# The setup of a two-block AdaLN kernel: a small first group of tables before the first segment, the rest of the setup inside the second turn

## The diff under test

The tables are loaded in two groups with a semaphore each. The first holds c, the first segment of x, the modulation weights of the first block (now in the weight ring), part of the constants, the columns and the projection weights. Behind it TensorE makes only the first norm's shift and scale columns, and each engine enters turn -2 by its own waits; `started` and `seg_open` no longer hold the turns. All else of the setup stands in two functions named `late_setup` in turn -1: that of TensorE comes behind the transposes of that turn's norm, that of VectorE behind the substitution. The gates are computed on four partitions, one for each batch, stored to DRAM, and spread to all partitions by four DMAs.

```diff
@@ -522,35 +524,47 @@
         h_d = nc.dram_tensor("h_d", (E1 * REGION + T1, D), F32, kind="Internal").ap()
         y_d = nc.dram_tensor("y_d", (TILES1 * T1, D), F32, kind="Internal").ap()
         x_d = nc.dram_tensor("x_d", (NSEG, P, B, D), F32, kind="Internal").ap()
+        g_d = nc.dram_tensor("g_d", (B, 2, 2, D), F32, kind="Internal").ap()

         x_seg = ins["x"].rearrange("b (s p) d -> s p b d", p=SEG)
         out_seg = out.rearrange("b (s p) d -> s p b d", p=SEG)
         block = ctx.enter_context(nc.Block())

-        TABLES = [(w_qkv, "w_qkv"), (w_beta, "w_beta"), (w_o, "w_o"), (w_router, "w_router"), (w_in, "w_in"),
-                  (w_out, "w_out"), (w_emb, "w_emb"),
-                  (cols, "cols"), (c_cols, "c_cols")]
-
-        wmod = [arena[:, 12288 + i * KC * 1536:12288 + (i + 1) * KC * 1536].rearrange("p (k n) -> p k n", k=KC)
-                for i in range(2)]
-
-
-        masks = arena[:, 9216:9216 + LEVELS * 64]
+        EARLY_TABLES = [(c_cols, "c_cols"), (cols, "cols"), (w_qkv, "w_qkv"), (w_beta, "w_beta")]
+        TABLES = [(w_o, "w_o"), (w_router, "w_router"), (w_in, "w_in"), (w_out, "w_out"), (w_emb, "w_emb")]
+        NEARLY = 16 * (len(EARLY_TABLES) + 2)
+        NTAB = 16 * (len(TABLES) + 2 + P // ROW_TILE + KC + HG * B)
+
+
+        flat_ring = ring[:, :, :].rearrange("p s c -> p (s c)")
+        wmod = [[flat_ring[:, k * 1536:(k + 1) * 1536] for k in range(KC)],
+                [arena[:, at_:at_ + 1536] for at_ in (11264, 18528)]]
+        g_rows = ring[0:B, 3, :].rearrange("b (a g d) -> b a g d", a=2, g=2)
+        half_rows = ring[0:B, 4, 0:2 * D]
+
+
+        masks = arena[:, 8704:8704 + LEVELS * 64]
         apart = arena[:, 4608:4608 + P].bitcast(I32)
         counting = arena[:, 5120:5120 + TILES1].bitcast(I32)

         @block.sync
         def _(sp):
+            sp.dma_start(c_cols[:], ins["c_cols"]).then_inc(early_in.handle, 16)
+            sp.dma_start(X_next, x_seg[0:1].rearrange("a p b d -> (a p) b d")).then_inc(*up16(x_next_in))
+            sp.dma_start(ring[:, 0:3, :].rearrange("p s c -> p (s c)").rearrange("p (k n) -> p k n", k=KC),
+                         ins["wmod"][0]).then_inc(early_in.handle, 16)
+            m0, m1 = CONSTS["masks"][0], CONSTS["sel"][0]
+            sp.dma_start(consts[:, 0:m0], ins["consts"][:, 0:m0]).then_inc(early_in.handle, 16)
+            for t, name in EARLY_TABLES[1:]:
+                sp.dma_start(t[:], ins[name]).then_inc(early_in.handle, 16)
             for t, name in TABLES:
                 sp.dma_start(t[:], ins[name]).then_inc(tables_in.handle, 16)
             sp.dma_start(rows[:, :], ins["rows"].partition_broadcast(P)).then_inc(tables_in.handle, 16)
-            m0, m1 = CONSTS["masks"][0], CONSTS["sel"][0]
-            sp.dma_start(consts[:, 0:m0], ins["consts"][:, 0:m0]).then_inc(tables_in.handle, 16)
             for r in range(0, P, ROW_TILE):
                 sp.dma_start(consts[r:r + E0, m0:], ins["consts"][0:E0, m1:]).then_inc(tables_in.handle, 16)
             sp.dma_start(masks, ins["consts"][:, m0:m1]).then_inc(tables_in.handle, 16)
-            for i in range(2):
-                sp.dma_start(wmod[i], ins["wmod"][i]).then_inc(tables_in.handle, 16)
+            for k in range(KC):
+                sp.dma_start(wmod[1][k], ins["wmod"][1, :, k]).then_inc(tables_in.handle, 16)
             for g in range(HG):
                 for b in range(B):
                     sp.dma_start(H3[:, g, b, 1:3], ins["h0"][:, g]).then_inc(tables_in.handle, 16)
...
@@ -560,16 +574,12 @@
                     return s.handle, s.base(seg) + k


-                if seg == PRE:
-                    sp.wait_ge(started.handle, 4)
-                    sp.sem_inc(seg_open.handle, 1)
                 def load_next():

                     sp.dma_start(X_next, x_seg[seg + 2:seg + 3].rearrange("a p b d -> (a p) b d")).then_inc(*up16(x_next_in))

-                if pre and not rest:
-                    if nxt:
-                        sp.wait_ge(pre_tr.handle, pre_tr.base(seg - 1) + KC)
+                if pre and nxt and not rest:
+                    sp.wait_ge(pre_tr.handle, pre_tr.base(seg - 1) + KC)
                     load_next()

                 def load(n):
...
@@ -621,6 +631,13 @@
                         src = u_d[c // 2, :, c % 2].rearrange("g s t -> s g t")
                         sp.dma_start(NA[CH * c:CH * c + CH, 0].rearrange("p h b t -> p (h b) t"), src)\
                             .then_inc(*up16(u_in))
+                if seg == -1:
+                    sp.wait_ge(gate_rows_ok.handle, 1)
+                    sp.dma_start(g_d, g_rows).then_inc(gate_rows_out.handle, 16)
+                    sp.wait_ge(gate_rows_out.handle, 16)
+                    for a in range(2):
+                        for g in range(2):
+                            sp.dma_start(gates[:, a, g], g_d[:, a, g].partition_broadcast(P)).then_inc(gates_in.handle, 16)
                 if pre and rest:
                     sp.wait_ge(*at(q_ready, 1))
                     load_next()
...
@@ -701,13 +718,9 @@
         def _(act):
             me = "act"

-            NTAB = 16 * (len(TABLES) + 5 + P // ROW_TILE + HG * B)
-            act.wait_ge(tables_in.handle, NTAB)
+            act.wait_ge(early_in.handle, NEARLY)
             act.activation(silu_c[:, :, :, :].rearrange("p a k b -> p (a k b)"),
                            c_cols[:, :, :, :].rearrange("p a k b -> p (a k b)"), ACT.Silu).then_inc(silu_done.handle, 1)
-            act.wait_ge(emb_sum.handle, 1)
-            act.activation(emb_rnorm[:, :], bank[1][:, 0:E1], ACT.Sqrt).then_inc(emb_root.handle, 1)
-            act.wait_ge(emb_root.handle, 1)
             act.sem_inc(started.handle, 1)

             def turn(seg, rest, nxt, pre):
...
@@ -720,7 +733,7 @@
                     act.wait_ge(s.handle, s.count)

                 if seg == PRE:
-                    act.wait_ge(seg_open.handle, 1)
+                    act.wait_ge(mod_first.handle, 2)

                 def norm_root(n):
                     act.wait_ge(*at(ln_var_ok, n + 1))
...
@@ -998,6 +1011,9 @@
                     act.wait_ge(*at(pre_var, 1))
                     act.activation(ln_std[:, :], ln_var[:, :], ACT.Sqrt).then_inc(*up(pre_root, me))
                     next_columns()
+                    if nxt:
+                        act.wait_ge(emb_sum.handle, 1)
+                        act.activation(emb_rnorm[:, :], bank[5][:, 0:E1], ACT.Sqrt).then_inc(emb_root.handle, 1)

                 if pre:
                     take_projection(0, 0)
...
@@ -1100,58 +1115,64 @@

             once(dve.memset(past[:, :, :, :], 0.0))
             once(dve.memset(S0[:, :, :, :], 0.0))
-            dve.wait_ge(tables_in.handle, NTAB)
-            once(dve.tensor_scalar(H3[:, :, :, 0].rearrange("p g b e -> p (g b) e"),
-                                   H3[:, :, :, 2].rearrange("p g b e -> p (g b) e"), -1.0, None, ALU.mult))
-            esq = arena[:, 4096:4096 + KC * E1].rearrange("p (k e) -> p k e", k=KC)
-            dve.tensor_tensor(esq, w_emb[:, :, :], w_emb[:, :, :], ALU.mult).then_inc(emb_sq.handle, 1)
-            dve.wait_ge(silu_done.handle, 1)
-            c_wide = arena[:, 0:2 * KC * B * P].rearrange("p (a j) -> p a j", j=P)
-            once(dve.memset(c_wide, 1.0))
-            dve.tensor_tensor(c_wide, c_wide, silu_c[:, :, :, :].rearrange("p a k b -> p (a k b)").unsqueeze(2)
-                              .to_broadcast([P, 2 * KC * B, P]), ALU.mult).then_inc(emb_sq.handle, 1)
-
-            dve.wait_ge(mod_cols.handle, 1)
-            once(dve.tensor_copy(shift_scale[:, :, :, :, :].rearrange("p a w k b -> p (a w k b)"), bank[0][:, 0:64]))
-            for blk in range(2):
-                for w in (1, 3):
-                    v = shift_scale[:, blk, w].rearrange("p k b -> p (k b)")
-                    once(dve.tensor_scalar(v, v, 1.0, None, ALU.add))
-            dve.wait_ge(emb_root.handle, 1)
-            once(dve.tensor_scalar(emb_rnorm[:, :], emb_rnorm[:, :], 1e-8, None, ALU.add))
-            once(dve.reciprocal(emb_rnorm[:, :], emb_rnorm[:, :]))
-            dve.sem_inc(mod_cols.handle, 1)
-
-            half_t = arena[:, 8192:8192 + 512]
-            for i in range(8):
-                g = gates[:, i // 4, (i // 2) % 2, 2 * (i % 2):2 * (i % 2) + 2].rearrange("p b d -> p (b d)")
-                dve.wait_ge(mod_rows.handle, i + 1)
-                once(dve.tensor_scalar(half_t, bank[i][:, :], 0.0, 2.0, ALU.is_ge, ALU.mult))
-                once(dve.tensor_scalar(g, bank[i][:, :], -1.0, 0.25, ALU.mult, ALU.max))
-                once(dve.tensor_tensor(g, g, bank[i][:, :], ALU.max))
-                once(dve.scalar_tensor_tensor(g, half_t, -1.0, g, ALU.add, ALU.mult))
-            for n in range(NCH):
-                blk = slice(BLK * n, BLK * n + BLK)
-                once(dve.tensor_copy(near_masks[blk, 0:BLK], ident[blk, blk]))
-                once(dve.tensor_copy(near_masks[blk, BLK:].rearrange("p (l j) -> p l j", l=INNER),
```

(151 more changed lines are left out.)

## The computation

```python
mod = (_silu(L0_c) @ L0_wmod).reshape(L0_c.shape[0], 6, 1, -1)
sa, ca, ga, sb, cb, gb = (mod[:, 0], mod[:, 1], mod[:, 2], mod[:, 3], mod[:, 4], mod[:, 5])
ga = (2 * (ga >= 0) - 1) * jnp.maximum(jnp.abs(ga), 0.25)
gb = (2 * (gb >= 0) - 1) * jnp.maximum(jnp.abs(gb), 0.25)
h = _layernorm(x, axis=-1) * (1 + ca) + sa
x = x + ga * _L0_attn_ref(h, ...)     # q, k, v with a short convolution, then the delta rule over time
h = _layernorm(x, axis=-1) * (1 + cb) + sb
x = x + gb * _L0_ffn_ref(h, ...)      # 2 shared and 16 routed experts, top 2
# the same with L1_c, L1_wmod: sa, ca, ga, sb, cb, gb
x = x + ga * _L1_attn_ref(h, ...)     # complex linear recurrence over time
...
x = x + gb * _L1_ffn_ref(h, ...)      # 8 experts, top 2 by cosine with the embeddings
return x
```

## Baseline

| what | value |
|---|---|
| time, median of 3 runs (lowest to highest) | 3429.49 us (3412.36 to 3441.58) |
| the profiled execution: time / span | 3430.47 us / 3428.6 us |
| mean granted TensorE clock | 0.830 |
| TensorE busy (matmul) | 2650.8 us, 77% |
| VectorE busy | 1755.3 us, 51% |
| ScalarE busy | 1195.9 us, 35% |
| the chain that ended last, by engine | PE 65%, DVE 16%, ACT 9%, issue 5%, POOL 2%, DMA 1% |

### Its profile

How to read it: one execution, slowest core, us unless ns; L and a number is a source line. 1 busy time by engine, 2 the same in 40 slices (tenths; PEclk the granted TensorE clock), 3 DMA queues, 4 the chain that set the end, 5 groups by cost and what they waited for, 6 DMA issues and landing times.

```text
span 3428.6 us, 77336 instructions
## 1 busy us (share of the span) xinstructions
PE 2650.8 (77%) x33792; PEld 1953.3 (57%) x33792; DVE 1755.3 (51%) x3803; ACT 1195.9 (35%) x2340; POOL 565.9 (17%) x613
## 2 busy tenths in 40 slices
PE   3468778978896988788788968886696669999980
PEld 3245456556545655565565456555554558888870
DVE  4544766485658547663956575466449310000005
ACT  0322453254326324532543363245125312222210
POOL 0004200600150052006002500430000000000006
PEclk8668886988697888868887978798597789999995
DMA  2122201401120122014011201220110056665545
GB/s 80 31 63 56 51 9 51 98 8 45 45 68 8 45 68 50 8 51 98 9 45 51 62 8 45 68 45 2 57 49 2 16 187 195 194 194 195 195 158 168
DMA packets 229986, 247.00 MB, mean 72 GB/s; under 512 B 147409, under 2 KB 187217, under 8 KB 227345
## 3 DMA queue, kind: packets, MB, share of 16 engines
q1 hardware_dynamic: 223504, 225.27, 22.2%
q0 software_dynamic: 6144, 16.79, 1.5%
HBM read 195.88 MB, written 46.14 MB: 71 GB/s over the span
## 4 chain that ended last, share of the span: by engine, by line
PE 65%; DVE 16%; ACT 9%; issue 5%; POOL 2%; DMA 1%; SPq 1%; POOLq 0%; DVEq 0%; ACTq 0%
PE banks L1944 19%; PE banks L2468 8%; PE banks L2487 8%; PE banks L2259 4%; PE banks L2176 3%; PE banks L2279 2%; PE banks L2284 2%; PE banks L1954 2%; PE banks L2211 2%; POOL arena L1884 2%; DVE hT L1525 2%; PE banks L2046 1%; PE banks L2087 1%; PE banks L2018 1%; ACT arena L895 1%
## 5 line engine op out<-in xcount | busy, mean ns | idle before, releaser
L1944 PE MATMUL banks<-hT,ring 128*128 128x512 f32 x640 | 298.1, 623 | 7.8 <-DVE arena L1377 7.8
L1861 POOL DMA_INDIRECT h_d<-h_tok,pos_now x64 | 65.9, 1030 | 1427.0 <-DVE pos_now L1700 1271.7
L2259 PE MATMUL banks<-arena 32*32 32x64 f32 (+2 forms) x6144 | 189.6, 302 | 137.4 <-ACT arena L906 62.8
L1082 ACT ACTIVATE arena<-banks,arena 128x256 f32<-128x256 f32 x312 | 130.7, 470 | 457.1 <-PE banks L2468 457.1
L2468 PE MATMUL banks<-arena 128*128 128x256 f32 x1248 | 276.6, 380 | 0.0
L2487 PE MATMUL banks<-arena 128*128 128x256 f32 x1248 | 275.7, 379 | 0.0
L2259 PEld LDWEIGHTS banks<-arena 32*32 32x32 f32 (+2 forms) x6144 | 168.5, 180 | 177.6 <-issue 99.5
L2468 PEld LDWEIGHTS banks<-arena 128*128 128x128 f32 x1248 | 237.7, 191 | 32.8 <-issue 0.4
L2259 PE MATMUL banks<-arena,xn 32*32 32x64 f32 (+2 forms) x6144 | 167.2, 290 | 113.7 <-DVE xn L1533 61.5
L2487 PEld LDWEIGHTS banks<-arena 128*128 128x128 f32 x1248 | 234.2, 190 | 30.3
L1944 PE MATMUL banks<-arena,ring 128*128 128x512 f32 x512 | 224.0, 595 | 6.2 <-ACT arena L852 6.2
(11 more groups left out here) (350 smaller groups left out, 4840.9 us busy)
## 6 DMA issues: line engine op xcount, KB each, us to landing
arena<-in_w_ring SPq DMA_DIRECT2D x78, 1024.0 KB, 5.0
ring<-in_w_ring SPq DMA_DIRECT2D x104, 512.0 KB, 4.4
arena<-h_d SPq DMA_DIRECT2D x39, 256.0 KB, 5.3
y_d<-arena SPq DMA_DIRECT2D x39, 256.0 KB, 5.8
n_d<-NA SPq DMA_DIRECT2D x8, 1024.0 KB, 3.8
arena<-n_d SPq DMA_DIRECT2D x16, 512.0 KB, 6.0
u_d<-arena SPq DMA_DIRECT2D x8, 1024.0 KB, 3.8
NA<-u_d SPq DMA_DIRECT2D x32, 256.0 KB, 5.9
```

The lines of the kernel that those rows point to most:

```text
L1082: ins_ = act.activation(hid1[:, i % 2, t], bank[pair][:, half * T1:(half + 1) * T1], ACT.Gelu, bias=b1[:, i % 2, t:t + 1])
L1944: i_ = mm(dst, w[:, k, cols_], rhs(src, k), start=(k == 0), stop=(k == n - 1))
L2259: i_ = mm(bank[4 * hg + h][keys, b * width:(b + 1) * width], K2[rows_, r, b, keys], q, start=(r == 0), stop=(r == 1), skip_group_check=True)
```

## A guess before measuring

The prediction took a serial setup ahead of the first norm, at 80.16 us, to bound this stretch of the kernel. Its sum was 3429.5 - 61.7 + 1 = 3369 us, range 3342 to 3396.

## Measured

Run time went down by 1.4%.

The changed kernel takes 3376.35 us (median of 10 runs, 3368.46 to 3389.88) where the kernel before takes 3426.36 us (median of 10 runs): a ratio of 0.9858, with a 95% interval of 0.9837 to 0.9879, or 50.0 us less. The forecast was 3369 us. The profiled execution of the changed kernel took 3380.54 us.

The account below looks back on a forecast made before the run.

Parts of the forecast that it names:

- The start, step by step: Ahead of the first layer norm: four things remain, so it starts near 18.5 us instead of 80.2, 61.7 us earlier.
- the landing of the early group: Table loads ahead of the first norm: about 3.1 MB by shapes, estimated to take 13 to 15 us.
- The late setup's own work costs nothing where it stands: Second turn: TensorE's part hidden by VectorE's substitution; VectorE's estimated 11.4 us stands beside 13.7 us of store and reload.
- 0 to 2 us given back: Second turn: moved setup work returns 0 to 2 us, 1 in the sum; gates' broadcast needed only some 70 us later.
- strongest case on the other side: Whole kernel: mean clock grant falling from 0.83 to 0.80 adds 84 us on TensorE, to 3453 us; slower given 0.02.

## Review

### Why the prediction was right, and which term of its sum was short

**The main cause of the gain.** The kernel became 50.0 us faster because the setup that stood ahead of the first segment was serial, and the change takes most of it off that path: the first layer norm starts at 16.55 us instead of 80.16 us. One part of those 63.6 us was measured apart. With the late setup put back ahead of the first segment, in its new and smaller form, the norm started at 51.49 us and the kernel took 3411.04 us, 34.7 us more: this is what the move to the second turn, with the early tables that it allows, is worth. The other 80.16 - 51.49 = 28.7 us are, by difference, less work, no meeting and an early x. The largest part of them that the traces show is the gates: 32 VectorE operations on 128 partitions, 48.21 to 71.4 us before, against eight on four partitions, 41.40 to 47.1 us in that run, 17.5 us apart. No run tested the smaller gates alone.

**The start, step by step: right.** The prediction put the landing of the early group at 13 to 15 us from its 3.1 MB, and it had landed at 12.1 us, a little sooner; it put SiLU, 16 matmul pieces and two VectorE operations at 0.2, 3.4 and 0.5 us, and they took 0.22, 3.55 and 0.4 us. It had the norm at 18.5 us; it came at 16.55 us. Making the engines wait for all tables first cost 13.6 us at the norm and 15.2 us in the total, so about 15 of the 50 us need the split of the tables.

**The meeting of the engines.** Before the change all engines had to report to SyncE before it loaded the first x; the prediction gave that meeting no term of its own. It does matter, by way of the queue: with the meeting alone put back the norm came 6.75 us later, because x was then issued behind the late tables and took 7.5 us to land.

**The late setup's own work costs nothing where it stands: right.** The prediction placed it beside the substitution and the store and reload of the substituted blocks. VectorE's part was estimated at 11.4 us beside 13.7 us of transfers; it took 117.81 to 129.16 us, 11.35 us, beside 14.0 us. TensorE's part was over at 96.4 us, 35 us before TensorE had anything else to do. At the first delta matmul of turn -1 the lead was still 62.9 us of 63.6 us.

**The step that failed: "0 to 2 us given back".** The prediction's sum gave back 1 us for the work moved to the second turn; 13.7 us were given back, 7.3 of them in one stretch. The prediction asked when the gates are needed (70 us later) and when they are made, and found room. It did not ask what their transfer would run beside. The four transfers of 512 KB, and behind them x and the first weights of segment 0, fell into the stretch in which TensorE does 512 short matmuls for the delta rule. That stretch, from the first of these matmuls to the second projection, took 24.6 us instead of 17.3 us, and TensorE stood still in it twice, for 3.53 and 3.21 us, with nothing that the profile shows to wait for. With all these transfers held back until its end, and nothing else changed, it took 15.4 us; with only the gates held back, 19.8 us in one run. So bulk transfers beside this stretch cost TensorE 9.2 us, 4.8 us of it by the gates. In the total, 3369.93 instead of 3376.35 us with all of them held back, the spread of the runs hides it. With the late setup put back ahead of the first segment, so that none of it was in this turn, the gaps were there as well (4.3 and 3.2 us): they are not that code's.

**How transfers stop an engine that reads none of them.** TensorE's gaps fall at the same places of its program in the changed kernel and in the runs that held transfers back or moved the setup: between the two lie 128 matmuls and 128 weight loads, that is 256 instructions. In each gap the trace has one packet on the queue that it calls "instruction"; the profile's page has 266 such packets with 4.36 MB, 16.4 KB each, which is 64 bytes for each of 256 instructions, and the trace has 68,177 instructions of TensorE, its sequencer's included, which is 266.3 times 256. In the first gap the row of the DMA queues, 139.7 to 143.5 us, and the page's row for the whole execution read so (packets, MB, share of 16 engines):

```profile
q1 hardware_dynamic: 1040, 1.25, 105.0%
q8 instruction: 1, 0.02, 1.6%
...
q8 instruction: 266, 4.36, 0.5%
```

All 16 DMA engines are full, and one packet of 16.4 KB stands among 1040 of the kernel's. The profile names no releaser for the gaps, but the times of the packets do. The packets of the two gaps start at 141.27 and 147.22 us and take 0.96 and 1.07 us, and TensorE goes on 1.27 and 1.39 us after their ends; the two gaps with only the gates held back, the one with all held back and the two of the kernel before end 1.27 to 1.51 us after such a packet too. So the gaps are waits for TensorE's own program. The packet itself is not slower beside the bulk transfers; it starts late: from one packet's start to the next it took 8.3 and 6.0 us here, and 3.8 and 3.5 us with all transfers held back. The Trainium skill, page "Runtime: NRT & Kernel Launch", section "Instruction fetch mechanics", says that the sequencer fetches its program by its own DMA queue in 16 KiB blocks of 256 instructions, and that the cost of crossing a block is mostly hidden. This trace agrees with the 256, and by count with the second: at 226 of the 266 crossings TensorE stands still for 0.2 us or less. But two crossings cost 6.7 us here beside bulk transfers, and one still 1.1 us without.

Such waits are not new with the change. In the profiled execution of the changed kernel 37 of them, each over 0.2 us and each ending 1.2 to 1.6 us after a packet of TensorE's program, come to 53.0 us; in that of the kernel before there are 36 with 43.6 us. No run shows how much of that lies on the path.

**The clock.** The gaps cost a second time: TensorE's granted clock was 0.86 over the first gap, in which it was idle, and 0.50 from the end of that gap on. In the 6.4 us behind the second gap the changed kernel's trace has a granted clock of 0.50, which is 1.2 of 2.4 GHz:

```profile
150.00:156.40 6.40, 6.40 (x148) 6.10 (x147) 0.00 (x0) 0.22 (x1) 0.00 (x0) 0.50 0.10 38
```

Over the whole stretch the grant was 0.64 against 0.83 with the transfers held back, and the same matmuls took 17.81 instead of 14.24 us. The prediction's own strongest case on the other side, a lower clock for the whole kernel, did not come: the mean grant was 0.829 against 0.830.

**The sum.** 63.6 us at the first norm, less 0.8 us up to the first delta matmul, less 7.3 us in the stretch, less 1.7 us up to segment 0's first norm leave 53.9 us, of which 49.9 us reached the end of the profiled execution. Most of the last 4 us goes in the last segment: set side by side instruction by instruction, TensorE's lead is still 52.6 us at 2590 us of the kernel before and 49.5 us at 2690 us. The run with the transfers held back loses 3.5 us there too, against the same execution of the kernel before, so it isn't these transfers; the cause stays open, and single executions of the changed kernel spread from 3368 to 3390 us.

**How near the forecast came.** By the prediction's sum the gain was 61.7 - 1 = 60.7 us, and 50.0 us were measured: the start gave 1.9 us more than forecast, and 12.7 us more were given back. That the forecast time missed by only 7 us is in part luck: it set out from 3429.5 us, and the kernel before takes 3426.36 us over 10 runs.

### What to carry to other kernels

A serial setup is worth cutting to what the first stage needs; the rest belongs where an engine waits for a transfer anyway, and the room there can be read from the chain before the work is moved. For every transfer that a change moves, ask not only when its data are made and needed but what runs while it moves: a stretch of many short instructions was a bad neighbour here, because the engine's own program came late beside full DMA engines. Waits of an engine that the profile puts down to nothing are worth setting beside the packets on the instruction queue. A load that the first stage needs should be issued ahead of the bulk of the tables, since a wait in front of its issue costs its place in the queue as well.

### What the runs showed of the hardware that was not expected

TensorE stood still for 3 to 4 us, in the midst of matmuls whose operands were all there, until a packet of its own program had landed, while the DMA engines were full. With such transfers the changed kernel has gaps of 3.53 and 3.21 us in the stretch, with only x and the weights 0.76 and 1.56 us, and with none of them one gap of 1.11 us: the 256 instructions ahead of that one had passed in 1.9 us (137.7 to 139.6 us), while the packets of the program started 3.5 to 3.8 us apart, so this row of short matmuls ran ahead of its own program even undisturbed. ScalarE's table load for SiLU, which ran at 0.74 us where one wait stood ahead of the function, came at 24.42 us when a second wait stood there, and its 1.28 us then lay on the path.
